# One exponential for the two heads of a pair in the last unit of an attention

**Profiler page.** The page is one execution under the profiler, slowest core; times in us unless marked ns, Lnnn a source line. Parts: engine busy times, 40 slices in busy tenths (PEclk is TensorE's granted clock), DMA queues, the critical chain, the costliest instruction groups (busy, mean ns, idle before and its releaser), DMA issues. The chain is left out here.

```text
span 4327.6 us, 73235 instructions
## 1 busy us (share of the span) xinstructions
PE 3913.0 (90%) x28512; PEld 1925.4 (44%) x28512; DVE 3386.9 (78%) x5997; ACT 2883.9 (67%) x5460; POOL 245.3 (6%) x192
## 2 busy tenths in 40 slices
PE   6799999889999897999988999879999987999988
PEld 3333333433333573333346678733333343333347
DVE  5899999489999558999943224479999957999954
ACT  2488888548888634888842323328888872888864
POOL 2000000100000211000010000030000012000012
PEclk9899999989999998999998989989999998999999
DMA  5300000130000013000000010040000004000000
GB/s 178 96 13 13 13 9 9 46 113 15 13 14 13 24 37 106 13 13 17 9 12 30 1 42 1 5 154 9 13 13 12 10 21 138 13 13 17 13 22 24
DMA packets 79367, 143.90 MB, mean 33 GB/s; under 512 B 15629, under 2 KB 33614, under 8 KB 76715
## 3 DMA queue, kind: packets, MB, share of 16 engines
q1 hardware_dynamic: 73544, 133.33, 9.8%
q10 hardware_dynamic: 5478, 5.90, 0.4%
HBM read 94.90 MB, written 44.27 MB: 32 GB/s over the span
## 5 line engine op out<-in xcount | busy, mean ns | idle before, releaser
L952 DVE TENSOR_REDUCE at_mpart<-at_mxp 128x1 f32<-128x512 f32 (+1 forms) x4174 | 2667.5, 705 | 99.8 <-PE at_mxp L793 87.3
L917 ACT ACTIVATE at_probs<-at_scores 128x512 f32<-128x512 f32 (+1 forms) x4377 | 2327.2, 603 | 343.2 <-PE at_scores L819 330.1
L793 PE MATMUL at_mxp<-kst,qst 62*128 62x512 f32 x4352 | 1444.1, 445 | 100.4 <-DMA kst<-k_parts 54.6
L819 PE MATMUL at_scores<-qst,kst 64*128 64x512 f32 (+1 forms) x4377 | 1469.0, 437 | 0.4 <-ACT at_probs L917 0.4
L833 PE MATMUL at_acc<-at_probs,at_vst 128*32 128x256 f32 (+3 forms) x13320 | 1326.9, 470 | 142.6 <-ACT at_probs L917 117.8
L819 PEld LDWEIGHTS at_scores<-qst,kst 64*128 64x128 f32 (+1 forms) x4377 | 688.2, 184 | 970.0 <-ACT at_probs L917 849.4
L793 PEld LDWEIGHTS at_mxp<-kst,qst 62*128 62x128 f32 x4352 | 662.8, 188 | 167.5 <-issue 74.9
L833 PEld LDWEIGHTS at_acc<-at_probs,at_vst 128*32 128x32 f32 (+1 forms) x13320 | 264.4, 108 | 725.2 <-ACT at_probs L917 393.3
L1102 DVE RECIPROCAL op_rd<-op_po 128x16 f32<-128x16 f32 x80 | 18.6, 233 | 209.8 <-PE op_po L1055 209.5
L1796 DVE TENSOR_TENSOR ex_hid_low<-ctxT,ex_hid_high 128x512 fp32r<-128x512 f32 x56 | 38.7, 691 | 139.0 <-ACT ex_hid_high L1731 139.0
L899 ACT COPY at_vst<-at_scores 128x256 f32<-128x256 f32 (+1 forms) x71 | 26.4, 372 | 173.5 <-PE at_scores L843 173.5
(11 more groups left out here) (233 smaller groups left out, 3835.9 us busy)
## 6 DMA issues: line engine op xcount, KB each, us to landing
q_parts<-pj_parts SPq DMA_DIRECT2D x40, 512.0 KB, 6.2
qst<-q_parts SPq DMA_DIRECT2D x300, 64.0 KB
k_parts<-pj_parts SPq DMA_DIRECT2D x34, 512.0 KB, 5.9
kst<-k_parts SPq DMA_DIRECT2D x24, 400.2 KB
qst<-q_parts SPq DMA_DIRECT2D x300, 32.0 KB
kst<-k_parts SPq DMA_DIRECT2D x16, 512.0 KB
kst<-k_parts SPq DMA_DIRECT2D x24, 200.1 KB
kst<-k_parts SPq DMA_DIRECT2D x16, 256.0 KB
```

What stands on the lines that cost most here:

```text
L793: last = pe.matmul(mxp[:, n % 4, 0:width], qst[rows, u % QRING, i, qt * P:(qt + 1) * P], kst[rows, g, i, key:key + width], start=True, sto ...
L819: return pe.matmul(score_bank(h)[0:r, :], kst[rows, U % NG, j // 2, s * P:s * P + r], qst[rows, U % QRING, j // 2, :], start=True, stop=True)
L917: nc.scalar.activation(probs[0:r, G % 2, order[h], :], score_bank(h)[0:r, :], ACT.Exp, scale=1.0 / DH ** 0.5).then_inc(s_p.sem, 1)
L952: nc.vector.reduce_max(mpart[:, u % 2, e:e + step, i * QT + qt, part], mxp[:, n % 4:n % 4 + step, 0:whole[part][1]], AX).then_inc(s_mt.sem ...
```

**Starting point.**

- time, median of 3 runs: 4323.07 us (4319.8 to 4324.94)
- profiled execution, its own time: 4329.42 us
- span of the profiled execution: 4327.6 us
- TensorE busy: 3913.0 us (90%)
- VectorE busy: 3386.9 us (78%)
- ScalarE busy: 2883.9 us (67%)
- L917, exponentials out of `at_scores`: x4377, 2327.2 us, mean 603 ns
- L917, exponentials out of `at_mxp`: x167, 93.3 us, mean 759 ns

**Computes.**

```python
scores = jnp.einsum('bqhd,bkhd->bhqk', q, k) * scale
w = jax.nn.softmax(scores, axis=-1)
out = jnp.einsum('bhqk,bkhd->bqhd', w, v)
```

**Patch.** In the last unit (`U == NU - 1`) ScalarE waits for both scores of a pair and takes one exponential over two neighbouring banks, 128 x 1024, into the two neighbouring heads of `probs`; it counts two on `s_p`. The banks are used as three pairs: banks 0 and 1 of `mxp`, 2 and 3 of `mxp`, 0 and 1 of `scores`. Within a pair the bank follows the head's parity (`order[h] % 2`), which is why `order` is now filled ahead of the call of `score`. A score waits for the exponential of three pairs before. The units before the last are as they were.

```diff
             if h < LAST:
                 return scores[:, score_turn(h) % 3, :]
-            return mxp[:, (h - LAST) % 7, :] if (h - LAST) % 7 < 4 else scores[:, (h - LAST) % 7 - 4, :]
+            return pair_banks((h - LAST) // 2)[:, order[h] % 2, :]
+
+        def pair_banks(n):
+
+            return scores[:, 0:2, :] if n % 3 == 2 else mxp[:, n % 3 * 2:n % 3 * 2 + 2, :]
 
         def turn_before(h):
 
             if h < LAST:
                 return score_turn(h) - 3
-            return score_turn(h - 7) if h - LAST >= 7 else score_turn(LAST - 1)
+            return score_turn(h - 6 + (h + 1) % 2) if h - LAST >= 6 else score_turn(LAST - 1)
...
                 for k, j in enumerate((1, 0, 3, 2)):
+                    order.append(j)
                     score(U, s, j, h).then_inc(s_st.sem, 1)
-                    order.append(j)
...
                 act.wait_ge(s_av.sem, s_av.at(G - 1))
-                for h in range(HG * G, HG * G + HG):
+                for h in range(HG * G, HG * G + HG, 2) if U == NU - 1 else ():
+                    act.wait_ge(s_st.sem, s_st.at(score_turn(h + 1) + 1))
+                    j = min(order[h:h + 2])
+                    nc.scalar.activation(probs[0:r, G % 2, j:j + 2, :], pair_banks((h - LAST) // 2)[0:r, :, :], ACT.Exp,
+                                         scale=1.0 / DH ** 0.5).then_inc(s_p.sem, 2)
+                for h in range(HG * G, HG * G + HG) if U < NU - 1 else ():
```

**Forecast.** ScalarE's exponentials were taken to bound the last unit; 142 pairs saving 0.06 to 0.07 us each gave 9 to 10 us, less half a microsecond at the seams, for 4314.0 us, range 4310.0 to 4320.5.

**After the run.** The kernel needs nearly the same time, 0.14% less.

| | before | after |
|---|---|---|
| time, median of 22 runs each | 4324.82 us | 4317.86 us (4313.79 to 4322.53) |
| ratio of the times, 95% interval | 1 | 0.9986 (0.998 to 0.9992) |
| profiled execution, span | 4327.6 us | 4313.4 us |
| instructions in the span | 73235 | 73164 |
| ScalarE busy | 2883.9 us | 2875.8 us |

What follows compares the result with a forecast made beforehand.

Steps and rivals of the forecast that it cites:

- The price of a pair: Last unit, ScalarE: one 1024-column exponential costs 0.91 to 0.92 us in place of 0.98, saving 0.06 to 0.07 us.
- The sum: Five attentions' last units: 71 key tiles, so 142 pairs, save 9 to 10 us, less half a microsecond.
- The waits at the seams: At the seams, waiting for a pair's second score takes half a microsecond off the gain.
- TensorE's need: Key tile of a last unit: weighing 1.00 us plus four scores 0.73, 1.73 in all, under ScalarE's 1.83.
- nothing moves into the way: Last unit: a tile falls to 1.83 us while TensorE needs only 1.73, so TensorE does not become the limit.
- Six banks suffice: Last unit: next tile's first scores are there about 1.6 us after the previous tile was taken, 0.2 before ScalarE is free.
- The way to a slower kernel that was named: Last units, six banks for seven: ScalarE idling 0.2 us a tile loses 5 us over 71 tiles, 4328 us; slower 0.05.
- The gain reaches the end: After each attention: what follows starts from its last weighing, so the last units' saving shortens the whole kernel.

**Why the prediction was right in its mechanism and a little high in its sum.**

It was said that ScalarE sets the pace of an attention's last unit (the last 4 heads and 512 queries, where no maxima are left to take), that one exponential of 1024 columns costs 0.91 to 0.92 us against 0.98 for two of 512, that 142 pairs bring 9 to 10 us less half a microsecond, and that the kernel takes 4314.0 us, with a range of 4310.0 to 4320.5. Measured were 4317.86 us, 7.0 us under the 4324.82 of the kernel before, inside the range. A kernel more than 0.2% faster had been given the best chance, 0.50; it came out 0.14% faster, on the side that had been given 0.45.

**The main cause** is a fixed cost of each ScalarE instruction. In an unbroken queue the ends of exponentials lie 0.490 us apart at 512 columns and 0.917 us at 1024, so a pair costs 0.063 us less as one instruction, and a key tile (128 keys against 4 heads, two pairs) 1.833 us in place of 1.960. With the three pairs of banks kept and the one exponential split back into two, the kernel took 4324.7 us, where the kernel before took 4325.33 beside it; splitting it while leaving one wait and one count for both gave 4327.31, the same as the kernel before within its interval; and with two instructions of 256 columns for each head it took 4343.53 us, 18.2 more than the kernel before, where 284 more instructions at 0.063 us make 17.9. Neither the banks nor the semaphores carry the gain.

The Trainium skill (VectorE: DVE Perf Modes, the section on the TRN2 errata with its cycle table) gives ScalarE 1.2 GHz and one column a cycle, 0.833 ns; the runs agree with (0.917 - 0.490) / 512 = 0.834 ns. The Trainium skill (Perfetto Trace Analysis, Optimizing Scalar/DVE Operations) puts the fixed part for ScalarE on PSUM at about 51 ns and says that grouping into larger operations can pay if the engine is saturated; by that figure 142 pairs would save an estimated 7.2 us. The traces here show 63 ns, and the measured number decides.

**The price of a pair** was read before the change from a copy in the setup: 0.91 us from the start of a 128x1024 instruction to the start of the next. That was right to 0.01 us, though it was another function: no row from before the change showed that an exponential of 1024 columns costs what such a copy does.

**The sum was too large.** The forecast of 4314.0 us took 9.1 us off a starting point of 4323.07, the median of three runs; 22 runs put the kernel before at 4324.82, so 1.8 of the 3.9 us by which the forecast is low lie in the starting point. The other 2.1 us are the saving, 7.0 in place of 9.1. Its sum was rounded up from the start: 142 times 0.06 to 0.07 us is 8.5 to 9.9 us and not 9 to 10, and with the measured 0.063 it is 8.9. It also counted every key tile alike, 71 of them. The last units, from the first exponential to the last copy, became 8.2 us shorter (147.3 to 139.2). The term that was mis-sized is the last tile of the three attentions over 1601 keys, with 65 rows in place of 128. The distance from the weighing before it (the matmuls of the exponentials with the values) to its own weighing is read in the last attention before:

```profile
4180.76 1.06 PE L833 MATMUL at_acc<-at_probs,at_vst 128*32 128x512 f32 x8 [0.29 <-ACT at_probs L917]
...
4182.45 1.06 PE L833 MATMUL at_acc<-at_probs,at_vst 65*32 65x512 f32 x8 [0.63 <-ACT at_probs L917]
```

and after the change:

```profile
4164.92 1.06 PE L837 MATMUL at_acc<-at_probs,at_vst 128*32 128x512 f32 x8 [0.16 <-ACT at_probs L920]
...
4166.71 1.07 PE L837 MATMUL at_acc<-at_probs,at_vst 65*32 65x512 f32 x8 [0.72 <-ACT at_probs L920]
```

That is 1.69 us before and 1.79 after. This tile lost 0.10 us where 0.13 had been counted as gained, three times 0.23 us, 0.7 us in all.

**The waits at the seams**, where a last unit begins, were put at half a microsecond, and that was about their size. ScalarE is idle for 0.4 us ahead of the pairs that take `mxp`, 0.3 of it once, where the third attention's last unit begins. ScalarE's timeline there, before and after:

```profile
2175.62 2.77 ACT L917 ACTIVATE at_probs<-at_scores 128x512 f32<-128x512 f32 x5 [0.27 <-PE at_scores L819]
2178.38 2.06 ACT L917 ACTIVATE at_probs<-at_mxp 128x512 f32<-128x512 f32 x4
```

```profile
2167.77 2.78 ACT L926 ACTIVATE at_probs<-at_scores 128x512 f32<-128x512 f32 x5 [0.28 <-PE at_scores L823]
2170.86 1.94 ACT L920 ACTIVATE at_probs<-at_mxp 128x1024 f32<-128x1024 f32 x2 [0.31 <-PE at_mxp L823]
```

The first exponential of one head came without a gap, and the first of a pair waits 0.31 us for TensorE's scores. This lies ahead of the first exponential, so it is not in the 8.2 us. Inside each last unit one pair, the first of the third tile, ends 0.97 us after the one before it and not 0.92, which is 0.25 us in the five.

**TensorE's need** was put at 1.73 us a tile and is 1.66. The 0.73 us for four scores in it was their recorded duration, and the next instruction starts 0.67 us after their start. With the exponentials cut to 768 columns of 1024, which leaves out a part of the computation, TensorE was busy for 20.00 of 20 us, a tile took 1.66 us and the kernel 4304.1, beside 4323.06 for the kernel before. So ScalarE still limits after the change, and 0.17 us a tile is the most that a faster ScalarE could bring there. The claim that nothing moves into the way holds.

**Six banks suffice**, as was said: the first scores of a tile were to be there 0.2 us before ScalarE is free. The timeline of the kernel after, ScalarE and TensorE:

```profile
777.88 1.97 ACT L920 ACTIVATE at_probs<-at_mxp 128x1024 f32<-128x1024 f32 x2
...
778.14 0.50 PE L823 MATMUL at_mxp<-qst,kst 64*128 64x512 f32 x2
```

The pair of scores is there at 778.64. ScalarE takes it with the second of the two instructions, which starts one pair after 777.88, at 778.80 or a little later: 0.16 us to spare, and within the last units ScalarE shows no gap. The way to a slower kernel that was named, with ScalarE idle for scores, is real one step further: with two pairs of banks in place of three a tile took 2.04 us, the last units 3.3 us more than before the change, and the kernel 4329.63 us, where the kernel before took 4325.33 beside it.

**The gain reaches the end.** The difference in the last units and the difference of the medians go together: -8.2 and -7.0 us for the change, +17.0 and +18.2 with twice the instructions, +3.3 and +4.3 with two pairs of banks. Of the 1.2 us that are missing for the change, 0.3 are the wait at the seam. Whether the rest is lost somewhere or lies in the spread of the runs stays open; the interval of the gain, 3.5 to 8.6 us, holds the 8.2.

**What to carry to other kernels.**

Where ScalarE's queue never runs dry, price an instruction by the distance between neighbouring ends or starts of the same size, not by its recorded duration; the part that does not grow with the columns is what a wider instruction saves, and here it is small, 0.063 us of 0.49. Before halving the buffers that go round, look which engine's queue a wait would stand in: with four banks in place of six, a wait for a bank ahead of the weighing cost the last units 11.4 us, more than the 8.2 that the pairs brought. Price an odd last tile by itself, since one short tile can give back or take what the regular ones suggest.

**What the runs showed of the hardware that was not expected.**

In an unbroken run of exponentials of 512 columns the starts are recorded about 0.477 us apart and the ends 0.490, so that the recorded duration of equal instructions grows from 0.60 to about 0.83 us and then stays there; at the step from 128 to 65 rows it falls back to 0.60, and the next end comes after 0.245 us in place of 0.49. With 1024 columns that end comes after 0.876 us in place of 0.917. With 256 columns the last tile took 1.64 us in place of 2.21, from the weighing before it to its own:

```profile
4194.18 1.07 PE L837 MATMUL at_acc<-at_probs,at_vst 128*32 128x512 f32 x8 [0.54 <-ACT at_probs L921]
4195.82 1.07 PE L837 MATMUL at_acc<-at_probs,at_vst 65*32 65x512 f32 x8 [0.58 <-ACT at_probs L921]
```

The smaller the instructions, the more the short last tile gets back by these rows: 0.04 us with 1024 columns, 0.27 with 512 and 0.57 with 256. In the attentions over 2048 keys, whose last tile has 128 rows, no end comes early. What holds the ends back was not tried and stays open.

The second thing is how close the score matmuls follow each other: four of 64 rows x 512 columns, two on each half of the rows, take 0.67 us from the first start to the start of the weighing, though a single one is recorded with 0.39 us or more.
